# A graph layer's softmax probabilities turned by VectorE and DMA in place of TensorE transposes, with the two layers' steps interleaved

### Which function is being tuned?

```python
def layer(features, U, W1, b1, W2, b2, g_w, g_b, th_w, th_b, ph_w, ph_b, wo_w, wo_b, bn...):
    agg = einsum('vn,bvd->bnd', U, features)
    h = relu(agg @ W1 + b1)
    x = h @ W2 + b2                                        # 120 x 512
    g_x = maxpool2(conv(x, g_w, g_b)).transpose(0, 2, 1)   # 256 x 128
    theta_x = conv(x, th_w, th_b).transpose(0, 2, 1)       # 512 x 128
    phi_x = maxpool2(conv(x, ph_w, ph_b))                  # 128 x 256
    p = softmax(einsum('blc,bcm->blm', theta_x, phi_x))    # 512 x 256
    y = einsum('blm,bmc->blc', p, g_x).transpose(0, 2, 1)
    z = batchnorm(conv(y, wo_w, wo_b)) + x
    return einsum('nv,bvd->bnd', U, z) + z

for L in range(2):
    x = x + layer(relu(layernorm(x)), U, *weights[L])
```

### What does the change do?

- The eight TensorE transposes and the two copies to `probT` are gone. VectorE transposes each half of `prob` in 32x32 blocks into `turned_p` (two instructions of 128x512); a DMA writes `turned_p` (512 KB) to one of four buffers in DRAM, and four DMAs read it back into `probT` with the blocks in their places, in runs of 512 bytes.
- The product of `val` and `probT` and the addition to `xs` belong to item s-4 in place of s-2 and stand ahead of `f` on TensorE. `val` has 4 buffers, `x2` 5.
- `f` takes every fourth column of `x2` as its weights, in place of 128 neighbouring ones.
- Six graphs go through layer 0 first, then layer-1 and layer-0 steps alternate. The order within the step is changed on each engine, and SyncE's loop is unrolled. The instruction forms of the rest are the same.

```diff
-        h, aggT, h1, x2 = ... sb("x2", 128, 4, DIN)
+        h, aggT, h1, x2 = ... sb("x2", 128, XB, DIN)          # XB = 5
+        turned_p = sb("turned_p", 128, 2, 8, DIN // 4)
-        key, val = sb("key", N + 1, 2, NPOOL), sb("val", 128, 2, 2 * N)
+        key, val = sb("key", N + 1, 2, NPOOL), sb("val", 128, 4, 2 * N)
+        prob_dram = nc.dram_tensor("prob_dram", (4, 128, 2, 4, DIN // 4), F32, kind="Internal").ap()
...
+        LAG = 6
+        order = [(0, g) for g in range(LAG)]
+        for g in range(GRAPHS):
+            order += [(L, i) for L, i in ((1, g), (0, g + LAG)) if i < GRAPHS]
+        DEPTH, READS = 4, 4
... sync
+            def written(t):
+                sp.wait_ge(S["tp"], 2 * t + 2)
+                if t >= 4:
+                    sp.wait_ge(s_pr[t % 4], READS * 16 * (t // 4))
+                sp.dma_start(prob_dram[t % 4], turned_p[:, t % 2, :, :].rearrange("p (h f) x -> p h f x", h=2)).then_inc(s_pw[t % 4], 16)
+            def read(t):
+                sp.wait_ge(s_pw[t % 4], 16 * (t // 4) + 16)
+                reached(sp, "out", t - 2)
+                for f in range(4):
+                    sp.dma_start(probT[f * 32:(f + 1) * 32, t % 2, :, :].rearrange("m h (b x) -> m h b x", b=4),
+                                 prob_dram[t % 4, :, :, f, :].rearrange("(b m) h x -> m h b x", b=4)).then_inc(s_pr[t % 4], 16)
+            for s in range(T + DEPTH + 2):
+                if on(s - 2):
+                    written(s - 2)
+                if turn_of(s - DEPTH - 1):
+                    store(graph_of(s - DEPTH - 1))
+                if on(s - 1) and layer(s - 1) == 0 and graph_of(s - 1) + SLOTS < GRAPHS:
+                    reload_hw(graph_of(s - 1))
+                if turn_of(s - DEPTH - 2) and graph_of(s - DEPTH - 2) + SLOTS < GRAPHS:
+                    reload(graph_of(s - DEPTH - 2))
+                if on(s - 2):
+                    read(s - 2)
... tensor
-                    for half, s_norm in enumerate(("pna", "pnb")):
-                        reached(pe, s_norm, base, Z)
-                        for c in range(ROWCH):
-                            last = transpose(b_f[:, half * 512 + c * 128:half * 512 + (c + 1) * 128],
-                                             prob[:, Z % 2, c, half * 128:(half + 1) * 128], ident[:, :])
-                        last.then_inc(S["pt"], 1)
+                if on(V):                                                  # V = s - DEPTH; ahead of f
+                    reached(pe, "val", V)
+                    pe.wait_ge(s_pr[V % 4], READS * 16 * (V // 4 + 1))
+                    mm(b_u[0:N, :], val[:, V % 4, 0:N], probT[:, V % 2, 0, :], start=False, stop=False)
+                    mm(b_u[0:N, :], val[:, V % 4, N:2 * N], probT[:, V % 2, 1, :], start=False,
+                       stop=True).then_inc(S["out"], 1)
                     reached(pe, "key", Y)
+                    reached(pe, "exp", Y - 1)
                     for c in range(ROWCH):
-                        last = mm(b_f[:, c * NPOOL:(c + 1) * NPOOL], x2[0:N + 1, Y % 4, c * 128:(c + 1) * 128],
+                        last = mm(b_f[:, c * NPOOL:(c + 1) * NPOOL], x2[0:N + 1, Y % XB, c::ROWCH],
                                   key[:, Y % 2, :], start=True, stop=True)
... scalar
-                    A(probT[:, Z % 2, 0, :], b_f[:, 0:512], ACT.Copy).then_inc(S["pta"], 1)
+                if turn_of(X):
+                    A(aggT...); exponentials(0, 1); A(hw1...); exponentials(2); hidden(); exponentials(3)
+                else:
+                    hidden(); exponentials(0, 1, 2, 3)
... vector
-                    copy(probT[:, Z % 2, 1, :], b_f[:, 512:1024]).then_inc(S["ptb"], 1)
+                def turned_blocks(half, s_norm):
+                    reached(dve, s_norm, Z)
+                    V.transpose(turned_p[:, Z % 2, 4 * half:4 * half + 4, :].rearrange("p f (x c) -> p f c x", c=ROWCH),
+                                prob[:, Z % 2, :, half * 128:(half + 1) * 128].rearrange("p c (f x) -> p f c x", f=4)).then_inc(S["tp"], 1)
+                # order in a step: gp, phi of Y; stats; rinv of Z; x2 of X; normalise half 1 of Z;
+                #   turned_blocks(1), turned_blocks(0) of Z; xs of O = s - DEPTH; nmax of Y
```

More of the change, by code:

```diff
@@ L171, in build @@
                           wo=sb(f"wo_{L}", N, HID), col=sb(f"col_{L}", N, 8)))
-        SLOTS = 8
+        SLOTS, XB = 8, 5
         hw, hwo = sb("hw", N, SLOTS, HID), sb("hwo", N, 4, HID)
@@ L176, in build @@
         xs = sb("xs", N, SLOTS, DIN)
-        h, aggT, h1, x2 = sb("h", N, 2, DIN), sb("aggT", 128, 2, NC * N), sb("h1", HID, 2, N), sb("x2", 128, 4, DIN)
+        h, aggT, h1, x2 = sb("h", N, 2, DIN), sb("aggT", 128, 2, NC * N), sb("h1", HID, 2, N), sb("x2", 128, XB, DIN)
         phi, gp = sb("phi", HID, 2, NPOOL), sb("gp", HID, 2, NPOOL)
-        key, val = sb("key", N + 1, 2, NPOOL), sb("val", 128, 2, 2 * N)
+        turned_p = sb("turned_p", 128, 2, 8, DIN // 4)
+        key, val = sb("key", N + 1, 2, NPOOL), sb("val", 128, 4, 2 * N)
         prob, probT = sb("prob", 128, 2, ROWCH, NPOOL), sb("probT", 128, 2, 2, DIN)
@@ L196, in build @@
             pnegm pssq prstd ph phT phTs phw phws
-            stats lnr h agg aggT hw1p hw1 h1p h1 x2p x2 phip phi gpp gp keyp key valp val f nmax exp rinv pna pnb pt pta ptb out x"""
+            stats lnr h agg aggT hw1p hw1 h1p h1 x2p x2 phip phi gpp gp keyp key valp val f nmax exp rinv pna pnb tp out x"""
         S = {n: sem(n) for n in names.split()}
@@ L202, in build @@
         s_hwo = [sem(f"hwo{i}") for i in range(4)]
+        s_pw, s_pr = [sem(f"pw{i}") for i in range(4)], [sem(f"pr{i}") for i in range(4)]
         hw_dram = nc.dram_tensor("hw_dram", (GRAPHS, N, HID), F32, kind="Internal").ap()
+        prob_dram = nc.dram_tensor("prob_dram", (4, 128, 2, 4, DIN // 4), F32, kind="Internal").ap()
         LOADS = len(TABLES) + 1
@@ L254, in bank, with graph_of, on, turn_of @@
             return 0 if graph < BESIDE and graph % 2 == 0 else 512
+        LAG = 6
+        order = [(0, g) for g in range(LAG)]
+        for g in range(GRAPHS):
+            order += [(L, i) for L, i in ((1, g), (0, g + LAG)) if i < GRAPHS]
+        first_step = {g: t for t, (L, g) in enumerate(order) if L == 0}
+        seconds = list(itertools.accumulate(L for L, _ in order))
+        DEPTH, READS = 4, 4
         def layer(t):
-            return (t % 8) // 4
+            return order[t][0]
+        def graph_of(t):
+            return order[t][1]
         def slot(t):
-            return ((t % 16) // 8) * 4 + t % 4
+            return order[t][1] % SLOTS
         def second(t):
[L264 to L278, removed]
+            return seconds[t] - 1
+        def on(t):
+            return 0 <= t < T
+        def turn_of(t):
+            return on(t) and layer(t) == 1
+        def reached(eng, s, t):
+            if t >= 0:
+                eng.wait_ge(S[s], t + 1)
         @block.sync
@@ new lines, in read, with store @@
+            def read(t):
[4 more added lines that the diff above has]
+                                 prob_dram[t % 4, :, :, f, :].rearrange("(b m) h x -> m h b x", b=4)).then_inc(s_pr[t % 4], 16)
+            def store(g):
+                sp.wait_ge(S["x"], order.index((1, g)) + 1)
+                sp.dma_start(out[g], xs[:, g % SLOTS, :]).then_inc(s_out[g % SLOTS], 16)
@@ new lines, in reload, with reload_hw @@
+            def reload(g):
+                sp.wait_ge(s_out[g % SLOTS], 16 * (g // SLOTS) + 16)
+                sp.dma_start(xs[:, g % SLOTS, :], ins["x"][g + SLOTS]).then_inc(s_in[g % SLOTS], 16)
+            def reload_hw(g):
+                reached(sp, "h1p", first_step[g])
+                sp.dma_start(hw[:, g % SLOTS, :], hw_dram[g + SLOTS]).then_inc(s_hw[g % SLOTS], 16)
+            for s in range(T + DEPTH + 2):
[9 more added lines that the diff above has]
+                    read(s - 2)
@@ L340, in _ @@
             for b in range(SLOTS):
-                store(EIGHTS - 1, b)
-            for b in range(SLOTS):
-                sp.wait_ge(s_out[b], 16 * EIGHTS)
+                sp.wait_ge(s_out[b], 16 * (GRAPHS // SLOTS))
         @block.tensor
@@ L517, in _, with step @@
             pe.wait_ge(S["phws"], GRAPHS)
[L519 to L525, removed]
+            def step(s):
+                X, Y, Z, V = s, s - 1, s - 2, s - DEPTH
+                if turn_of(X):
+                    reached(pe, "h", second(X))
+                    reached(pe, "phi", Y - 1)
@@ L526, in step @@
                     for c in range(NC):
-                        last = transpose(b_a[:, c * N:(c + 1) * N], h[:, X % 2, c * 128:(c + 1) * 128], ident[0:N, 0:N])
+                        last = transpose(b_a[:, c * N:(c + 1) * N], h[:, second(X) % 2, c * 128:(c + 1) * 128], ident[0:N, 0:N])
                     last.then_inc(S["agg"], 1)
[L529 to L533, removed]
+                elif on(X):
+                    pe.wait_ge(s_hw[slot(X)], 16 * (graph_of(X) // SLOTS) + 16)
```

(234 more changed lines are left out.)

### Where does the old version spend its time?

The page is one execution under the profiler, slowest core; times in us unless marked ns, Lnnn a source line. Parts: engine busy times, 40 slices in busy tenths (PEclk is TensorE's granted clock), DMA queues, the critical chain, the costliest instruction groups (busy, mean ns, idle before and its releaser), DMA issues.

```text
span 3665.0 us, 54709 instructions
## 1 busy us (share of the span) xinstructions
PE 3249.0 (89%) x14446; PEld 2121.7 (58%) x14446; DVE 2525.0 (69%) x10221; ACT 1552.9 (42%) x4659; POOL 790.9 (22%) x2145
## 2 busy tenths in 40 slices
PE   5777956766544999999999999999999999999999
PEld 4666833433332666666666666666666666666665
DVE  6887699999996666666666666666666666666665
ACT  4777611111141444444444444444444444444444
POOL 1222123333331122111212111211121221122111
PEclk9999667667655999999999999999999999999999
DMA  3222200000010010111101111011110111101010
GB/s 102 84 85 85 75 12 1 1 1 1 5 43 17 22 28 22 31 37 31 28 22 31 31 37 28 22 28 31 34 34 22 29 28 32 40 22 28 22 34 17
DMA packets 93598, 117.32 MB, mean 32 GB/s; under 512 B 13887, under 2 KB 46723, under 8 KB 93299
## 3 DMA queue, kind: packets, MB, share of 16 engines
q1 hardware_dynamic: 93299, 113.89, 11.3%
HBM read 74.53 MB, written 39.32 MB: 31 GB/s over the span
## 4 chain that ended last, share of the span: by engine, by line
PE 72%; DVE 21%; ACT 4%; issue 3%; SPq 0%; DVEq 0%; DMA 0%; POOL 0%; ACTq 0%; POOLq 0%
PE ps_f L597 12%; PE ps_f L576 6%; PE ps_c L582 6%; PE ps_e L533 6%; PE ps_a L554 6%; PE ps_u L604 6%; PE ps_u L606 6%; PE ps_u L563 6%; PE ps_h L569 4%; PE ps_h L540 3%; PE ps_w L588 3%; PE ps_a L527 1%; DVE sb_hist L1262 1%; DVE sb_w_b L1253 1%; PE ps_f L362 1%
## 5 line engine op out<-in xcount | busy, mean ns | idle before, releaser
L916 POOL TENSOR_TENSOR sb_prob<-sb_prob,sb_rinv 128x512 f32<-128x512 f32 x256 | 331.1, 1293 | 2012.6 <-DVE sb_rinv L1518 2012.6
L767 ACT ACTIVATE sb_prob<-ps_f,sb_nmax 128x256 f32<-128x256 f32 x1024 | 474.3, 474 | 581.6 <-DVE sb_nmax L1542 581.6
L1542 DVE TENSOR_REDUCE sb_nmax<-ps_f 128x4 f32<-128x1024 f32 x256 | 313.6, 1225 | 380.2 <-PE ps_f L597 380.2
L597 PE MATMUL ps_f<-sb_key,sb_x 121*128 121x256 f32 x2048 | 486.3, 380 | 0.4 <-DVE sb_probT L1532 0.4
L597 PEld LDWEIGHTS ps_f<-sb_key,sb_x 121*128 121x128 f32 x2048 | 370.0, 191 | 39.8 <-issue 0.6
L1532 DVE COPY sb_probT<-ps_f 128x512 f32<-128x512 f32 x256 | 177.1, 692 | 189.1 <-PE ps_f L576 188.9
L1549 DVE SCALAR_TENSOR_TENSOR sb_xs<-ps_u,sb_ushift,sb_xs 120x512 f32<-120x512 f32 x256 | 192.3, 751 | 137.3 <-PE ps_u L606 137.3
L576 PE MATMUL ps_f<-sb_tab_ident,sb_prob 128*128 128x128 f32 x2048 | 265.3, 273 | 1.4 <-POOL sb_prob L916 1.4
L533 PE MATMUL ps_e<-sb_x,sb_gT 121*128 121x512 f32 x512 | 264.1, 597 | 0.8 <-DVE sb_x L1537 0.8
L554 PE MATMUL ps_a<-sb_x,sb_pT 121*128 121x512 f32 x512 | 264.0, 597 | 0.0
L582 PE MATMUL ps_c<-sb_W,sb_h 128*120 128x512 f32 x512 | 263.4, 596 | 0.5 <-ACT sb_h L781 0.5
(11 more groups left out here) (479 smaller groups left out, 6222.4 us busy)
## 6 DMA issues: line engine op xcount, KB each, us to landing
sb_xs<-in_x_dram SPq DMA_DIRECT2D x256, 240.0 KB, 3.0
out_dram<-sb_xs SPq DMA_DIRECT2D x128, 240.0 KB, 2.5
hw_dram<-sb_hwo SPq DMA_DIRECT2D x128, 60.0 KB, 1.6
sb_hw<-hw_dram SPq DMA_DIRECT2D x128, 60.0 KB, 2.2
sb_W<-in_L_gnn_W_dram SPq DMA_DIRECT2D x4, 256.0 KB
sb_b<-in_L_gnn_b_dram SPq DMA_DIRECT2D x2, 240.0 KB
sb_tab_own<-tab_own_dram SPq DMA_DIRECT2D x1, 225.0 KB
sb_tab_notown<-tab_notown_dram SPq DMA_DIRECT2D x1, 225.0 KB
```

The costliest lines, as they stand in the source:

```text
L597: last = mm(b_f[:, c * NPOOL:(c + 1) * NPOOL], x2[0:N + 1, Y % 4, c * 128:(c + 1) * 128], key[:, Y % 2, :], start=True, stop=True)
L767: last = A(prob[:, Z % 2, c, :], b_f[:, c * NPOOL:(c + 1) * NPOOL], ACT.Exp, bias=nmax[:, Z % 2, c:c + 1], accum_out=rsum[:, Z % 2, c:c + 1])
L916: P.tensor_tensor(prob[:, Z % 2, :, 0:128], prob[:, Z % 2, :, 0:128], rinv[:, Z % 2, :].unsqueeze(2).to_broadcast([128, ROWCH, 128]), ALU. ...
L1542: reduce(nmax[:, Y % 2, :], b_f[:, :].rearrange("p (k m) -> p k m", m=NPOOL), AX.X, ALU.max, negate=True).then_inc(S["nmax"], 1)
```

### How long did it take before?

| | |
|---|---|
| time, median of 3 runs (range) | 3664.23 us (3663.91 to 3667.8) |
| profiled execution: time / span | 3666.82 / 3665.0 us |
| busy over the whole span: TensorE, VectorE, ScalarE, GpSimd | 89%, 69%, 42%, 22% |
| busy within 2000 to 3640 us (1640 us): TensorE, VectorE, ScalarE, GpSimd | 1640.00, 1007.66, 731.57, 324.81 us |
| granted TensorE clock in that stretch | 1.00 |
| busy share of the 16 DMA engines in that stretch | 0.11, 29 GB/s |
| the chain of waits that ended last | TensorE 72%, VectorE 21%, ScalarE 4%, issue 3% |

### What did the forecast say?

The prediction took TensorE to bound the 256 steps: about 2475 us of steps plus 1190 us ahead of them, less 225 us for transposes, plus some 15 us of draining and round trip, gave 3455 us, range 3400 to 3590.

### Did it help?

Faster: a run takes 6.2% less time than it did.

The changed kernel takes 3440.24 us (median of 4 runs, 3438.03 to 3443.29) against 3666.02 us for the kernel before on the same chip: ratio 0.9382, 95% interval 0.9366 to 0.9398, or about 226 us less.

The account below looks back on a forecast made before the run.

Parts of the forecast that it names:

- TensorE bounds the steps, and the transposes are worth 0.88 us a step, 225 us in all: In the 256 steps: TensorE is busy without a gap; removing eight transposes saves 0.88 us each step, 225 us in all.
- What the change adds stays under a step: Added work on other engines and DMA must stay under a step of some 8.8 us; VectorE goes from 5.9 to 6.6.
- twice the copy's price: VectorE's two new transposes, if doubled from the copy's 0.69 us, would bring its step to 8.0 us, near the limit.
- The DMA fits "not by much": Per-step transfers through DRAM: at 81 ns a packet, 6.5 us of all 16 engines, 7.5 with existing traffic; fits narrowly.
- SyncE's order of write, landing, reads could bound the step at 10.5 us: SyncE's queue: waiting for the write before issuing reads might take 10.5 us a step, about 3880 us; slower had chance 0.17.
- The strided weight load: Score product on TensorE: a strided weight load at twice 190 ns would outlast its matmuls; a danger, not in the sum.
- Other waits were booked at nothing: Short TensorE waits around phi, the copies and aggT may go with the new order; no size given.
- The waits that the forecast thought might come back in second-layer steps: Second-layer steps: some TensorE waits may return as ScalarE fits aggT, hw1 and hidden layer between exponentials; no size given.
- Draining, some 15 us: End of the kernel: two more steps of draining and a DMA round trip add some 15 us.
- The sum within 15 us: Whole kernel: the terms sum to about 3455 us; chances 0.80 faster, 0.03 same, 0.17 slower.

### Why was the prediction right in the sum, and which steps were off?

The kernel fell from 3666 to 3440 us because eight transposes left TensorE in each of 256 steps, and TensorE sets the step. With eight idle transposes put back into the changed kernel and nothing else touched, it took 3660.54 us, 0.13% below the kernel before: 220 of the 226 us gained are TensorE's time for the transposes.

- **TensorE bounds the steps, and the transposes are worth 0.88 us a step, 225 us in all.** Right. In both kernels TensorE is busy without a gap at the full granted clock; put back, the transposes took 0.88 us on the chain of waits and 220 us of time.
- **What the change adds stays under a step.** Right, though its sizes were off. VectorE's transpose of 128x512 took 1.11 us where the forecast took the 0.69 us of the copy that it replaces, so VectorE is busy 7.03 us of an 8.77 us step (1122 of 1400 us), not 6.6. The forecast had allowed for twice the copy's price. With each transpose cut to half its width the kernel took 3442 us, no less than the changed kernel's 3440, so VectorE was not a limit. The Trainium skill, page "VectorE: DVE Perf Modes", section "The three transpose paths", says that VectorE turns only 32x32 blocks. This kernel is built on that, and moves the blocks into their places with one write and four reads per step; no run here shows what a larger block would do.
- **The DMA fits "not by much".** It fits easily: the forecast took 81 ns of engine time per packet, the mean of the kernel before, and came to 7.5 us a step, while the changed kernel shows a mean of 47 ns and 4.2 us (47.9% of 8.77 us). Before, 60% of the packets held 2 KB or more, now 17%; the mean of one mix was too high a price for the other. How much of the difference the packets' length makes, no run separates.
- **SyncE's order of write, landing, reads could bound the step at 10.5 us.** It did not: SyncE idles 3.1 us a step until VectorE has turned the blocks, and TensorE waited for the read-back once in the whole run, 1.2 us for the last item.
- **The strided weight load.** The scores now take every fourth column of `x2` as weights. The sum had no term for it; it was named only as a danger at twice its price. A load takes 323 ns in place of 190 and lengthens the score product on TensorE's chain from 1.74 to 1.85 us, 28 us in all by the trace. With neighbouring columns in its place the kernel took 3410 us, 30 us less. So eight loads, each 133 ns longer, lengthen the eight matmuls by 0.11 us together: most of that is hidden behind the matmuls, which took 218 ns each before (1.74 us for eight), and a part is not. The Trainium skill, page "SBUF — State Buffer", section "Door 1: The DMA port swizzle", tells of SBUF lines of 16 bytes where accesses within a line run at full bandwidth and each crossing pays. The longer load at a step of 16 bytes agrees with that, though no run here shows that it is the reason. The same passage lets one stride 4 fp32 for free; at that stride the load here was not free, and the measurement decides.
- **Other waits were booked at nothing.** In first-layer steps the theta product, which needs `phi` from VectorE, takes 0.43 us of the chain where it took 0.67: 0.24 us a step, or 31 us. In the kernel before, VectorE began `phi` as soon as its product was done and took 0.69 us, but TensorE had only one other product of 0.86 us to do meanwhile, and its weight load sat idle for 0.81 us until `phi` was there. In the changed kernel the hidden layer's second product, another 0.86 us, stands ahead of theta too, and `phi` is ready in time. This new order on TensorE was read from the two traces and not tried by itself. The alternation of the layers is not the cause: with that alone undone the kernel took 3440 us and first-layer steps in a row took the same 8.10 us. The waits that the forecast thought might come back in second-layer steps did not: the product with W1 takes 0.93 us where it took 0.97, another 5 us gained.
- **Draining, some 15 us.** It cost about 8. From the start of the last score product to the end of the last addition are 19.5 us (3419.1 to 3438.6), before 11.2 (3650.9 to 3662.1), and the last item's way through DRAM alone takes 8.0 (3427.7 to 3435.7). Filling the pipeline takes 4 us less than before (8.7 against 12.7 us from the first matmul of the steps to the first scores). In the profiled executions the steps also start 5 us later, which is not the change's doing: over the six profiled executions, with the same work ahead of the steps, that start moves between 1166 and 1179 us, the later the lower the mean granted clock of the first 700 us (0.87 down to 0.82).
- **The sum within 15 us.** That was in part luck. The waits that went, 31 and 5 us, and the strided load, 28 us the other way, were all missing from the sum and nearly cancel; draining was put 7 us too high.

### What carries over to other kernels?

Where one engine's stream has no gap, price a change by what it takes out of that stream and adds to it, instruction by instruction; all else only has to fit under the step, and here 1 MB of DMA and 1.1 us more of VectorE's time per step (5.9 to 7.0 us busy) cost nothing. Look for side effects of a new data layout in the bound engine: the layout that suits the block transposes made the weight load strided, and that alone cost 30 us. Look at the order within the bound engine's stream too: by the traces, one more product between `phi` and the product that reads it saved some 31 us. A reordering that leaves each step of the bound engine as it was, like the alternation of the layers here, need not show in the time at all.

### What did the runs show of the hardware beyond that?

- TensorE: a float32 weight load of 128 columns (121 rows, for the scores) takes 190 ns from neighbouring columns and 323 ns from every fourth one.
- VectorE: the transpose in 32x32 blocks of float32 takes 1.11 us for 128x512 and 0.64 us for 128x256, so an estimated 1.9 ns for a further element per partition and some 0.16 us beside (worked out from the two).
- DMA: with some 360,000 packets in 2200 us, mostly of 512 bytes, a packet took 47 ns of an engine on average (81 ns in the kernel before, where 60% held 2 KB or more), and a 512 KB write landed after 3.0 us in the median.
